# Cross-attention with adaptive layer norm: a written-out ending for the last units

## The edit

The four steps of the ending are replaced by a written-out `drain` on each computing engine. For units 126 and 127 the weights are normalised in place in pr, in two halves of 8 heads with a semaphore each; TensorE transposes them in fp32 into the banks of ps_s; ScalarE and VectorE split the turned halves into a buffer of their own, pt_last, and no DMA transpose is issued. Unit 127 is weighed into bank 1 of ps_v and split into a buffer of its own, o_last. Unit 126 is projected into ps_q, the others into ps_o. The low half of oT is awaited only ahead of the third pass. The softmax sums of unit 127 are one VectorE reduction over all 1024 columns, without GpSimd's half sums. The output of unit 127 is one VectorE instruction from ps_o into xr. SyncE keeps its steps; its turns for the two units are skipped.

```diff
+        pt_last = ctx_kept1[:, :, :].bitcast(F16).rearrange("p (u a) (g q) -> p u a g q", u=2, q=P)
+        o_last = ctx_kept[:, :].bitcast(F16).rearrange("p (a k n) -> p a k n", a=4, k=KC)
...
-            for i in range(4):
-                step(B, i)
+            drain()
...
             def turn_p(b, off, part):
-                if not exists(b, off):
+                if not exists(b, off) or last_two(b, off):
                     return
...
# GpSimd
+            def drain():
+                residual(B - 1, 4)
+                add_rows(B - 1, 4)
+                residual(B - 1, 5)
+                residual(B - 1, 6)
+                residual(B - 1, 7)
+                add_rows(B - 1, 5)
+                add_rows(B - 1, 6)
...
# ScalarE: output() reads ps_q for unit 126
+            def last_p(off, h):
+                u = late(off)
+                act.wait_ge(last_turned, 2 * u + h + 1)
+                act.copy(pt_last[:, u, 0, KC * h:KC * (h + 1), :], ps_s[:, h, :].rearrange("p (g q) -> p g q", q=P))\
+                   .then_inc(last_hi, 1)
+            def last_o():
+                act.wait_ge(pv_mm, UNITS)
+                act.copy(o_last[:, 0, :, :], ps_v[:, 1, :].rearrange("p (k n) -> p k n", k=KC)).then_inc(oT_hi_done, 1)
+            def drain():
+                output(B - 1, 4)
+                last_p(6, 0)
+                last_p(6, 1)
+                turned_o(B - 1, 5)
+                last_p(7, 0)
+                last_p(7, 1)
+                output(B - 1, 5)
+                turned_o(B - 1, 6)
+                last_o()
+                output(B - 1, 6)
...
# VectorE
+                if last_two(b, off):
+                    for h, done in enumerate((norm_first, norm_done)):
+                        hs = slice(NH // 2 * h, NH // 2 * (h + 1))
+                        dve.scalar_tensor_tensor(out=pr[:, off % 2, hs, :], in0=pr[:, off % 2, hs, :], scalar=P_UNIT,
+                                                 in1=rden[:, hs].unsqueeze(2).to_broadcast([P, NH // 2, LKV]),
+                                                 op0=ALU.mult, op1=ALU.mult).then_inc(done, 1)
+                    return
...
+            def last_sums():
+                dve.wait_ge(exp_done, UNITS)
+                dve.wait_ge(rden_done, UNITS - 1)
+                dve.tensor_reduce(den[:, :], pr[:, (UNITS - 1) % 2, :, :], AX_X, ALU.add).then_inc(den_done, 1)
...
+            def last_output():
+                dve.wait_ge(out_mm, UNITS)
+                dve.wait_ge(xr_ready, UNITS)
+                s = (UNITS - 1) % 4
+                dve.scalar_tensor_tensor(out=xr[:, s, :], in0=ps_o[:, :], scalar=unscale[:, 1:2], in1=xr[:, s, :],
+                                         op0=ALU.mult, op1=ALU.add).then_inc(y_last, 1)
+            def drain():
+                last_sums()
+                denominators(B - 1, 7)
+                last_p(6, 0)
+                last_p(6, 1)
+                normalise_p(B - 1, 7)
+                turned_o(B - 1, 5)
+                last_p(7, 0)
+                last_p(7, 1)
+                turned_o(B - 1, 6)
+                last_o()
+                last_output()
...
# TensorE
+            def turn_last(off, h):
+                if h == 0:
+                    pe.wait_ge(sub_done, UNITS)
+                    pe.wait_ge(last_lo, 2 * late(off))
+                    pe.wait_ge(norm_first, late(off) + 1)
+                else:
+                    pe.wait_ge(norm_done, unit(B - 1, off) + 1)
+                for g in range(KC):
+                    head = NH // 2 * h + 2 * g
+                    last = pe.transpose(ps_s[:, h, P * g:P * (g + 1)],
+                                        pr[:, off % 2, head:head + 2, :].rearrange("p h l -> p (h l)"), ident[:, :])
+                last.then_inc(last_turned, 1)
+            def drain():
+                turn_last(6, 0)
+                turn_last(6, 1)
+                weigh(B - 1, 5)
+                project_late(5, ps_o, (oT_hi, oT_lo))
+                turn_last(7, 0)
+                turn_last(7, 1)
+                weigh(B - 1, 6)
+                weigh(B - 1, 7)
+                project_late(6, ps_q, (oT_hi, oT_lo))
+                project_late(7, ps_o, (o_last[:, 0, :, :], o_last[:, 1, :, :]))
```

More of the change, by code:

```diff
@@ L222, in adaln_cross_attention @@
             sem(n) for n in ("s_mm", "mx_done", "sub_done", "exp_done", "p_hi_done", "p_split"))
+        norm_first, last_turned, last_hi, last_lo, y_last = (
+            sem(n) for n in ("norm_first", "last_turned", "last_hi", "last_lo", "y_last"))
         half_done, den_done, rden_done, norm_done, pv_mm, oT_hi_done, oT_done = (
@@ L247, in upto, with last_two, late @@
             return min(max(n, 0), UNITS) if isinstance(b, int) else n
+        def last_two(b, off):
+            return isinstance(b, int) and unit(b, off) >= UNITS - 2
+        def late(off):
+            return off - (PER - 2)
         def nth(b, off):
@@ L258, in batch_exists, with every_step @@
             return not isinstance(b, int) or b < B
-        def every_step(eng, step, prime):
+        def every_step(eng, step, prime, drain):
             prime()
@@ L346, in store @@
                     return
-                wait(sp, y_ready, upto(b, off))
+                if isinstance(b, int) and unit(b, off) == UNITS - 1:
+                    sp.wait_ge(y_last, 1)
+                else:
+                    wait(sp, y_ready, upto(b, off))
                 sp.dma_start(out_units[unit(b, off)], xr[:, off % 4, :]).then_inc(stored[off % 4], 16)
             def turn_p(b, off, part):
-                if not exists(b, off):
+                if not exists(b, off) or last_two(b, off):
                     return
@@ L612, in prime @@
                 key_lo(7)
-            every_step(pool, step, prime)
+            def drain():
[6 more added lines that the diff above has]
+                add_rows(B - 1, 6)
+            every_step(pool, step, prime, drain)
         @block.scalar
@@ L666, in output @@
                     wait(act, y_ready, unit(b, off - 1))
-                    act.activation(y[:, off % 2, :], ps_o[:, :], ACT.Copy, scale=unscale[:, 1:2]).then_inc(y_copied, 1)
+                    bank = ps_q if isinstance(b, int) and unit(b, off) == UNITS - 2 else ps_o
+                    act.activation(y[:, off % 2, :], bank[:, :], ACT.Copy, scale=unscale[:, 1:2]).then_inc(y_copied, 1)
             def values():
@@ L881, in value_hi @@
                                    ACT.Copy, scale=v_scale[:, 0:1]).then_inc(v_hi_done, 1)
-            every_step(act, step, prime)
+            def last_p(off, h):
[17 more added lines that the diff above has]
+                output(B - 1, 6)
+            every_step(act, step, prime, drain)
         @block.vector
@@ L1272, in prime, with last_p, last_o @@
                 output_bias()
-            every_step(dve, step, prime)
+            def last_sums():
+                dve.wait_ge(exp_done, UNITS)
+                dve.wait_ge(rden_done, UNITS - 1)
+                dve.tensor_reduce(den[:, :], pr[:, (UNITS - 1) % 2, :, :], AX_X, ALU.add).then_inc(den_done, 1)
+            def last_p(off, h):
+                u = late(off)
+                dve.wait_ge(last_hi, 2 * u + h + 1)
+                dve.tensor_tensor(pt_last[:, u, 1, KC * h:KC * (h + 1), :],
+                                  ps_s[:, h, :].rearrange("p (g q) -> p g q", q=P),
+                                  pt_last[:, u, 0, KC * h:KC * (h + 1), :], ALU.subtract).then_inc(last_lo, 1)
+            def last_o():
+                dve.wait_ge(oT_hi_done, UNITS)
+                dve.tensor_tensor(o_last[:, 1, :, :], ps_v[:, 1, :].rearrange("p (k n) -> p k n", k=KC),
+                                  o_last[:, 0, :, :], ALU.subtract).then_inc(oT_done, 1)
+            def last_output():
[16 more added lines that the diff above has]
+                last_output()
+            every_step(dve, step, prime, drain)
         @block.tensor
@@ L1477, in weigh @@
                     pe.wait_ge(vb_in, 32 * (b + off // PER))
-                wait(pe, oT_done, unit(b, off))
+                if not last_two(b, off) or late(off) == 0:
+                    wait(pe, oT_done, unit(b, off))
                 wait(pe, xT_done, upto(b, off + 10))
-                wait(pe, pT_landed[0], 16 * upto(b, off))
-                wait(pe, pT_landed[1], 16 * upto(b, off))
+                weights_t, bank = pt, 0
+                if last_two(b, off):
+                    pe.wait_ge(last_lo, 2 * late(off) + 2)
+                    weights_t, bank = pt_last[:, late(off)], late(off)
+                    if bank == 1:
+                        pe.wait_ge(norm_done, UNITS)
+                else:
+                    wait(pe, pT_landed[0], 16 * upto(b, off))
+                    wait(pe, pT_landed[1], 16 * upto(b, off))
                 if isinstance(b, int) and unit(b, off) == 0:
@@ L1486, in weigh @@
                         for e in range(2):
```

(27 more changed lines are left out.)

## What the kernel has to compute

```python
def _ada_ln(x, c, W_ss, b_ss):          # layer norm, then scale and shift from c
    ...
    return (1.0 + scale)[:, None, :] * h + bias[:, None, :]
# x_q [16, 1024, 512], x_kv [16, 64, 512], nh = 16 heads of dh = 32
xq = _ada_ln(x_q, t_vec, Wss_q, bss_q)
xkv = _ada_ln(x_kv, t_vec, Wss_kv, bss_kv)
q = (xq @ Wq + bq).reshape(B, Lq, nh, dh)
kv = (xkv @ Wkv + bkv).reshape(B, Lkv, 2, nh, dh)
k = kv[:, :, 0]
v = kv[:, :, 1]
scores = jnp.einsum('bqhd,bkhd->bhqk', q, k) / jnp.sqrt(jnp.float32(dh))
attn = jax.nn.softmax(scores, axis=-1)
out = jnp.einsum('bhqk,bkhd->bqhd', attn, v).reshape(B, Lq, H)
return x_q + (out @ Wp + bp)
```

## Baseline

| what | value |
|---|---|
| median of 3 runs | 1062.99 us |
| the profiled execution, its own time | 1062.06 us |
| its span in the trace | 1060.2 us |
| busy share of TensorE / VectorE / ScalarE / GpSimd | 96% / 93% / 74% / 79% |
| busy tenths in the last two of 40 slices: TensorE, VectorE | 6 and 5; 9 and 4 |
| DMA transpose pt<-p, issue to landing | 3.2 us |
| reduction of 128x1024 from ps_s on VectorE (L1091) | 1225 ns |
| scaling of ps_o into y on ScalarE (L667), each in the ending | 0.69 us |
| copy of ps_v into oT_hi on ScalarE (L651), each in the ending | 0.59 us |
| normalising 128x1024 on VectorE (L1083) | 1217 ns |

### One profiled run, no edit

How to read it: one execution, slowest core, us unless ns; L and a number is a source line. 1 busy time by engine, 2 the same in 40 slices (tenths; PEclk the granted TensorE clock), 3 DMA queues, 4 the chain that set the end, 5 groups by cost and what they waited for, 6 DMA issues and landing times.

```text
span 1060.2 us, 29080 instructions
## 1 busy us (share of the span) xinstructions
PE 1019.4 (96%) x10051; PEld 576.6 (54%) x10051; DVE 989.8 (93%) x1288; ACT 787.5 (74%) x1400; POOL 832.3 (79%) x933
## 2 busy tenths in 40 slices
PE   6999899999999999999999999999999999999965
PEld 2666555555555555555555555555555555555532
DVE  5775899999999999999999999999999999999994
ACT  2564677878787887878787878878787878877552
POOL 2372587979888897979898888979797988889454
PEclk8999999999999999999999999999999999999999
DMA  9231478877777778777777777777777777776775
GB/s 346 102 100 51 99 175 190 178 191 183 182 193 175 184 172 197 184 176 188 194 174 183 189 182 189 169 194 183 177 188 185 183 191 177 184 191 142 160 159 129
DMA packets 382386, 185.19 MB, mean 175 GB/s; under 512 B 324828, under 2 KB 328952, under 8 KB 382344
## 3 DMA queue, kind: packets, MB, share of 16 engines
q1 hardware_dynamic: 382320, 184.66, 71.4%
q10 hardware_dynamic: 24, 0.01, 0.0%
HBM read 77.90 MB, written 33.55 MB: 105 GB/s over the span
## 4 chain that ended last, share of the span: by engine, by line
PE 75%; DMA 7%; SPq 7%; DVE 4%; issue 4%; POOL 2%; ACT 0%; POOLq 0%; DVEq 0%; ACTq 0%
PE ps_q L1442 26%; PE ps_o L1503 26%; PE ps_s L1465 8%; PE ps_v L1487 8%; DMA pt<-p 6%; PE ps_v L1425 4%; SPq L369 3%; SPq L358 2%; DMA cx<-in_ctx_dram 1%; PE ps_v L1296 1%; SPq L334 1%; DVE v L1023 1%; DVE p L1107 0%; DVE cx L932 0%; PE ps_s L1367 0%
## 5 line engine op out<-in xcount | busy, mean ns | idle before, releaser
L527 POOL TENSOR_TENSOR xr<-y,xr 128x512 f32<-128x512 f32 x128 | 163.0, 1273 | 57.5 <-ACT y L667 55.7
L691 ACT CAST p<-ps_t 128x1024 f16<-128x1024 f32 x128 | 129.5, 1012 | 100.0 <-DVE ps_t L1083 98.3
L534 POOL TENSOR_TENSOR half_den<-pr 128x512 f32<-128x512 f32 x128 | 163.4, 1277 | 51.1 <-ACT pr L726 49.0
L503 POOL TENSOR_TENSOR xr<-xr,bp_row 128x512 f32<-128x512 f32 x128 | 163.0, 1273 | 0.8 <-DMA xr<-in_x_dram 0.8
L1091 DVE TENSOR_REDUCE mx<-ps_s 128x16 f32<-128x1024 f32 x128 | 156.8, 1225 | 7.1 <-PE ps_s L1465 2.8
L1107 DVE TENSOR_TENSOR p<-ps_t,p 128x1024 f16<-128x1024 f32 x128 | 156.6, 1223 | 4.0 <-ACT p L691 2.7
L1083 DVE SCALAR_TENSOR_TENSOR ps_t<-pr,ps_v 128x1024 f32<-128x1024 f32 x128 | 155.8, 1217 | 0.3
L1099 DVE TENSOR_TENSOR pr<-ps_s,mx 128x1024 f32<-128x1024 f32 x128 | 155.6, 1215 | 0.1
L726 ACT ACTIVATE pr<-pr,exp_scale 128x1024 f32<-128x1024 f32 x128 | 146.3, 1143 | 10.6 <-DVE pr L1099 10.6
L702 ACT ACTIVATE q_hi<-ps_q,cur_bq 128x512 f16<-128x512 f32 x126 | 86.6, 687 | 89.1 <-PE ps_q L1442 89.1
L1503 PE MATMUL ps_o<-wp_hi,oT_hi 128*128 128x512 f16 x512 | 132.3, 381 | 13.5 <-DVE oT_lo L1058 13.5
(11 more groups left out here) (211 smaller groups left out, 1878.4 us busy)
## 6 DMA issues: line engine op xcount, KB each, us to landing
x_in<-in_x_dram SPq DMA_DIRECT2D x128, 256.0 KB, 3.2
xr<-in_x_dram SPq DMA_DIRECT2D x128, 256.0 KB, 3.1
out_dram<-xr SPq DMA_DIRECT2D x128, 256.0 KB, 3.1
pt<-p SPq DMA_TRANSPOSE x256, 3.2
raw<-in_L_xcond_Wss_kv_dram SPq DMA_DIRECT2D x4, 512.0 KB, 5.9
cx<-in_ctx_dram SPq DMA_DIRECT2D x4, 512.0 KB, 10.9
wss_q_raw<-in_L_xcond_Wss_q_dram SPq DMA_DIRECT2D x4, 512.0 KB, 10.9
raw<-in_L_xcond_Wkv_dram SPq DMA_DIRECT2D x2, 1024.0 KB, 13.8
```

Source lines behind the costliest of these rows:

```text
L503: pool.tensor_tensor(xr[:, s, :], xr[:, s, :], bp_row[:, :], ALU.add).then_inc(xr_ready, 1)
L527: pool.tensor_tensor(xr[:, s, :], y[:, off % 2, :], xr[:, s, :], ALU.add).then_inc(y_ready, 1)
L534: pool.tensor_tensor(half_den[:, :, :], pr[:, off % 2, :, 0:LKV // 2], pr[:, off % 2, :, LKV // 2:LKV], ALU.add).then_inc(half_done, 1)
```

## On the chip

The edit hardly moved the run time (-0.39%).

The kernel after takes 1059.1 us, the median of 15 runs (1055.0 to 1062.51), against 1062.99 us of 15 runs of the kernel before on the same chip (1061.79 to 1065.44). The ratio is 0.9961, with a 95% interval of 0.9948 to 0.9973: 0.39% faster, about 4.1 us. The profiled execution took 1058.62 us, with a span of 1056.8 us.

What follows compares the result with a forecast made beforehand. Bound by a chain of waits through the last units: closing projections ending at 1052.8 instead of 1055.6 us, plus 1.3 us from the output, gave about 4.1 us; less 0.5 us for the clock, 1059.4 us, range 1058.2 to 1062.0.

Steps and rivals of the forecast that it cites:

- a chain through the last units: Last 25 us of the 1060.2 us span: bound by waits through the last units, not by any engine's throughput.
- The walk through the new orders: Ending on VectorE and TensorE: last split ends near 1046.6 us, unit 127 weighed by 1047.5, span ends near 1056.1.
- the projection of unit 126 now stands between the last weighing and the last projection: Closing TensorE projections: 2.6 us each, lasting until 1052.8 us, against 1055.6 before.
- The gain up to the last weighing: Ending, with both DMA turns off the chain: unit 127 weighed by 1047.5 us, 3.9 us earlier than 1051.43.
- The one-instruction output: Last output: one 0.7 us VectorE instruction replaces 0.69 us of ScalarE and 1.26 us of GpSimd, another 1.3 us gained.
- everything up to unit 124's projection stays as it is: Span ahead of the ending: nothing changes until that projection ends at 1037.46 us.
- The doubt about the clock: TensorE's ending: half clock on the 24 closing matmuls takes back the 4.1 us and a little more, about 1064.0 us.
- the 0.5 us taken off for the clock: TensorE's ending: allowance against the gain of about 4.1 us, since the clock was granted 0.50 there before.

## Review

### Why the prediction was right

The prediction forecast 1059.4 us, from 1058.2 to 1062.0, faster; 1059.1 us was measured, against 1062.99 us before (ratio 0.9961). The direction and the path through the last units were right; that the number came out so close is in part luck, as shown below. The main cause is that TensorE transposes the weights of the last two units: by DMA, into the same separate buffers and in the same order, the kernel took 1064.53 us, no better than the kernel before on its chip (1064.36 us), and the last unit was weighed 11.89 us after its exponential instead of 9.00. Part of that loss is TensorE's clock, which fell while it waited for the DMA; with the clock held up the turns alone are worth 2.84 us.

From the end of the last unit's exponential to the end of the span it was 23.25 us before and is 18.49 us after. These 4.76 us come apart as follows, each term a difference between single profiled executions. With TensorE at full clock in both kernels, 2.84 us are the two DMA turns against TensorE's transposes. 0.47 us are the written-out order and the separate buffers together (12.31 us in the kernel before with matmuls of no use in TensorE's waits up to the end, 11.84 us with DMA turns in the new order and such matmuls); no run separates the two. 1.28 us are the half clock at which TensorE ran unit 125's projection in the old ending, which vanished when matmuls of no use filled its waits. From the last weighing to the end it is 0.17 us: behind the last projection 4.63 us in that kept-busy kernel before became 3.35, 1.28 us less, by the output in one VectorE instruction, and the projection of unit 126, moved in front of the last one, took back 1.11 us.

Point by point:

- That the ending is a chain through the last units, not an engine's throughput, held: the chain of the kernel after has no DMA transpose in it, and shortening it by 4.76 us shortened the span, by 3.4 us in the profiled pair.
- The walk through the new orders, instruction by instruction, was close. It put the weighing of the last unit 9.65 us after its exponential; 9.00 us was measured. Most steps on VectorE and TensorE's turn of the last unit (1.04 us instead of 1.2) were a little shorter than assumed, so VectorE's last subtraction came 0.8 us early.
- That the projection of unit 126 now stands between the last weighing and the last projection, 2.6 us each, held: 2.70 and 2.60 us in the chain.
- The gain up to the last weighing, 3.9 us in the forecast, was put down to the turns alone. The sum set the span before, which had the half clock in its ending, against a walk at full clock, so 1.3 us of the 4.1 us was that half clock, unnamed. The turns were 2.84 us and the order and buffers 0.47 us.
- The one-instruction output was said to give another 1.3 us. From the last matmul to the end it went from 4.60 to 3.35 us, and with that output alone back on ScalarE and GpSimd it was 4.59 us again. In the times of ten runs of that kernel this 0.12% could not be seen (ratio 0.9961 with and without).
- The step that failed is that everything up to unit 124's projection stays as it is. That projection ended at 1037.46 us before and 1038.82 us after. No instruction ahead of it had changed, but in the profiled execution two steps had run partly at the half clock, 8.2 us each instead of 6.6, and the kernel after had been 1.9 us ahead until then. Where the half clock falls differs between executions.
- The doubt about the clock, that the closing matmuls might run at half speed, was right in kind and wrong in place. The closing matmuls ran at full clock in the kernel after, where TensorE's longest wait in the ending was 0.82 us. It is the kernel with DMA turns in which the half clock fell on them, after 4.27 us of idle time, and cost 2.5 us (weighing and closing projections took 8.69 us instead of 6.15). In the profiled pair the ending was 0.65 us shorter than forecast and the lead was 1.9 us, against 3.2 us of half clock ahead of the ending. So the 0.5 us taken off for the clock was near the mark by a balance of larger terms, which is luck; what the same balance is over all 15 runs, no run shows.

The old ending shows the half clock in numbers: the projection of unit 125 took 4.2 us, at a granted clock of 0.50, against 2.77 us at full clock once matmuls of no use filled the waits around it. The Trainium skill, page "TensorE: Matmul & The Clock Gate", Part 1, says that the throttled clock is the default and activity releases it. On what activity does, the trace agrees: in the last steps and endings of the profiled executions the half clock followed waits of 1.7 to 4.3 us, and where matmuls of no use filled them the granted clock stayed at 1.00. The same page of the Trainium skill, also in Part 1, puts matmuls of 512 columns 426.7 ns apart when cold and 215.7 ns when warm; here the weight loads of that slow projection started 0.42 to 0.43 us apart, and twelve matmuls at full clock took 2.6 us, 0.217 us each.

### What to carry to other kernels

Where a pipeline drains, price each hop of the last unit's chain by its latency, not its throughput: a DMA transpose that hardly shows in the steady state (TensorE waited 8.6 us for it in all 128 units together) cost 2.8 us for the last unit here, and a written-out ending with TensorE's idle time used for the turn took that back. Look also at what a wait does to TensorE behind it, since a wait of 4.3 us cost another 2.5 us through the clock. And compare endings from a fixed event to the end of the span: in profiles of kernels with the same ending these intervals repeated within 0.1 us, while whole executions of the kernel after spread over 7 us. That holds only for endings at the same clock: filling the waits of the old ending took 1.28 us off it.

### What the runs showed of the hardware

- Matmuls whose result nobody reads made a kernel faster. With eight of them in each of the last four steps the kernel before went from 1064.36 to 1061.1 us (ratio 0.9973, interval 0.9960 to 0.9985).
- The spread between executions goes with TensorE's clock. In 15 runs of the kernel after the span was 1053.2 us at a mean granted clock of 0.996 and 1060.7 us at 0.990; in 26 runs of the kernel before on one chip 1059.2 us at 0.994 and 1065.6 us at 0.989. The half clock falls on different places: in the profiled execution of the kernel before on the ending, in that of the kernel after on steps 12 to 24 us before the end of the last exponential.
- Eight fp32 transposes of 128x128 on TensorE took 1.04 to 1.16 us at the full clock, and the copy and subtraction of a turned half 0.6 and 0.7 us; the DMA transpose of one 128x1024 fp16 half took 3.2 us from issue to landing in the kernel before, 3.4 to 3.5 us (medians) where the last turns went into separate buffers, and 1.2 to 1.4 us of SyncE's queue.
